# A feed-forward layer's low-rank product made feature-major, with its rows in (rank, expert) order and one turned gate tile per group

**Profile.** How to read it: one execution, slowest core, us unless ns; L and a number is a source line. 1 busy time by engine, 2 the same in 40 slices (tenths; PEclk the granted TensorE clock), 3 DMA queues, 4 the chain that set the end, 5 groups by cost and what they waited for, 6 DMA issues and landing times.

```text
span 1187.6 us, 22283 instructions
## 1 busy us (share of the span) xinstructions
PE 1165.7 (98%) x7668; PEld 958.2 (81%) x7668; DVE 890.3 (75%) x1693; ACT 434.9 (37%) x688; POOL 468.4 (39%) x278
## 2 busy tenths in 40 slices
PE   5999999999999999999999999999999999999998
PEld 4788888888888888888888888888888888888887
DVE  7878777877777787777777777777777777786653
ACT  4543324343333334345433334343334334441110
POOL 5552435344344434366443444242535344520000
PEclk9999999999999999999999999999999999999999
DMA  7411222222222222232112222122222222100001
GB/s 251 159 61 33 73 56 55 73 54 53 68 55 70 55 54 55 61 114 78 43 44 70 56 53 64 46 69 54 73 55 55 58 67 55 61 24 20 35 36 54
DMA packets 155867, 76.29 MB, mean 64 GB/s; under 512 B 139056, under 2 KB 139184, under 8 KB 155696
## 3 DMA queue, kind: packets, MB, share of 16 engines
q1 hardware_dynamic: 120032, 69.07, 20.5%
q10 hardware_dynamic: 35024, 4.54, 2.3%
q0 software_dynamic: 768, 2.10, 0.6%
HBM read 55.92 MB, written 4.19 MB: 51 GB/s over the span
## 4 chain that ended last, share of the span: by engine, by line
PE 92%; DVE 3%; POOL 1%; SPq 1%; ACT 1%; issue 1%; DMA 1%; ACTq 0%; DVEq 0%
PE proj_ps L1168 16%; PE proj_ps L1170 15%; PE proj_ps L1169 15%; PE y_ps L1168 11%; PE y_ps L1170 11%; PE y_ps L1169 11%; PE attn_ps L1434 6%; PE soft_ps L1353 6%; PE attn_ps L1184 1%; SPq L351 1%; PE soft_ps L1303 1%; POOL swapped L497 1%; DMA resid<-x_dram 1%; DVE stats L796 1%; PE soft_ps L1401 0%
## 5 line engine op out<-in xcount | busy, mean ns | idle before, releaser
L497 POOL TENSOR_TENSOR swapped<-swapped,sin_t 128x512 f32<-128x512 f32 x160 | 234.4, 1466 | 530.6 <-ACT swapped L634 530.6
L1168 PE MATMUL proj_ps<-x_hi,wq_hi 128*128 128x512 f32 x512 | 207.5, 405 | 0.2 <-DVE x_lo L826 0.2
L1168 PE MATMUL y_ps<-wo_hi,o_hi 128*128 128x512 f32 x512 | 200.7, 392 | 0.3 <-DVE resid L894 0.3
L1170 PE MATMUL proj_ps<-x_hi,wq_lo 128*128 128x512 f32 x512 | 200.5, 392 | 0.0
L1169 PE MATMUL proj_ps<-x_lo,wq_hi 128*128 128x512 f32 x512 | 199.7, 390 | 0.0
L1170 PE MATMUL y_ps<-wo_hi,o_lo 128*128 128x512 f32 x512 | 199.5, 390 | 0.0
L1169 PE MATMUL y_ps<-wo_lo,o_hi 128*128 128x512 f32 x512 | 199.4, 389 | 0.0
L729 ACT CAST o_hi<-attn_ps 128x512 fp32r<-128x512 f32 x128 | 68.7, 588 | 301.5 <-PE attn_ps L1434 301.5
L894 DVE SCALAR_TENSOR_TENSOR resid<-y_ps,gate_gain,resid 128x512 f32<-128x512 f32 x128 | 95.3, 745 | 77.7 <-PE y_ps L1170 77.6
L633 ACT COPY swapped<-proj_ps 64x512 f32<-64x512 f32 x160 | 93.3, 583 | 139.5 <-PE proj_ps L1170 138.1
L861 DVE TENSOR_TENSOR q_rot<-proj_ps,swapped 128x512 f32<-128x512 f32 x128 | 88.4, 690 | 44.0 <-DVE proj_ps L845 25.0
(11 more groups left out here) (132 smaller groups left out, 1870.5 us busy)
## 6 DMA issues: line engine op xcount, KB each, us to landing
raw<-wo_dram SPq DMA_DIRECT2D x32, 512.0 KB, 3.4
raw<-wq_dram SPq DMA_DIRECT2D x30, 512.0 KB, 3.3
raw<-wkv_dram SPq DMA_DIRECT2D x15, 512.0 KB, 3.3
v_tok<-straight SPq DMA_DIRECT2D x372, 16.0 KB
prob_t<-straight SPq DMA_DIRECT2D x336, 16.0 KB, 1.8
raw<-ctx_t_dram SPq DMA_DIRECT2D x8, 512.0 KB, 5.9
out_dram<-q_rot SPq DMA_DIRECT2D x16, 256.0 KB, 2.0
prob_t<-straight ACTq DMA_DIRECT2D x240, 16.0 KB, 1.9
```

The lines of the kernel that those rows point to most:

```text
L497: nc.gpsimd.tensor_tensor(swapped[:, u % 2, :], swapped[:, u % 2, :], sin_t[:, g * GROUP:(g + 1) * GROUP], ALU.mult).then_inc(sin_done, 1)
L1168: nc.tensor.matmul(ps, l_hi, r_hi, start=begin and i == 0, stop=False)
L1170: done = nc.tensor.matmul(ps, l_lo, r_hi, start=False, stop=end and i == len(parts) - 1)
```

**Timings so far.**

| | before |
|---|---|
| median of 3 runs | 1189.73 us |
| profiled execution, its own time | 1189.51 us |
| its span in the trace | 1187.6 us |
| TensorE (PE) busy | 1165.7 us, 98% |
| VectorE (DVE) busy | 890.3 us, 75% |
| ScalarE (ACT) busy | 434.9 us, 37% |
| GpSimd (POOL) busy | 468.4 us, 39% |
| chain that ended last, share of PE | 92% |
| granted TensorE clock, mean | 1.00 |

**Task.**

```python
q = einsum('bsd,rd->bsr', x, Wq_w)            # x: layer-normed tokens, router width 16
scores = einsum('bsr,er->bse', q, keys)       # 64 experts
top_vals, top_idx = top_k(scores, 16)
top_w = softmax(top_vals)
gate = sum(one_hot(top_idx, 64) * top_w[..., None], axis=-2)
z = einsum('bsd,nd->bsn', x, A_w)             # n = expert * 8 + rank, 512 columns
z_gated = z * gate, one gate per expert
out = einsum('bsn,on->bso', z_gated, B_w) * 2.0
x = x + tanh(g_ffn) * out
```

**Patch.** The low-rank product becomes feature-major: 128 of A's 512 rows are the stationary operand, a group's 512 tokens stream, and the product is four banks per group, features on the partitions. A's columns are reordered to (rank, expert) when they are split, and B's rows when they are loaded, so that each bank of 128 rows is two ranks of all 64 experts. The gates are written twice side by side, turned once per group (four transposes), copied to SBUF, and multiply every bank in place in PSUM; `turn_bottleneck` is gone. The gated bank is split in PSUM's own layout into high and low parts that `expand` takes directly. The router's high and low parts stand side by side in one stationary of 32 columns, which takes two matmuls per chunk and not three, and the keys stand twice. B comes in 32 DMAs and not two, after the values' moves; the keys' load becomes two. The order of all calls behind the last attention iteration is new: a group's `expand` calls now run among the next group's `bottleneck` calls.

```diff
@@ -250,23 +251,44 @@
 
         a_hi, a_lo = c_hi[:, :, 0:N_B], c_lo[:, :, 0:N_B]
         b_hi, b_lo = c_hi[:, :, N_B:N_B + E], c_lo[:, :, N_B:N_B + E]
-        router_raw = raw[:, 0, 0:EC * P].rearrange("p (c n) -> p c n", c=EC)
-        router_hi, router_lo = wkv_hi[:, 0, :, :], wkv_lo[:, 0, :, :]
-        route = k_rot[0:ROUTER, 0:GROUP]
+
+
+        router_raw = raw[:, 0, 0:EC * ROUTER].rearrange("p (c n) -> p c n", c=EC)
+        router = wkv_hi[:, 0, :, :]
+        router_hi, router_lo = router[:, :, 0:ROUTER], router[:, :, ROUTER:2 * ROUTER]
+        route = k_rot[0:2 * ROUTER, 0:GROUP]
         logits, struck = [swapped[:, 0, i * GT * EXPERTS:(i + 1) * GT * EXPERTS].rearrange("p (t e) -> p t e", t=GT)
                           for i in range(2)]
         weight = swapped[:, 1, 0:GT * EXPERTS].rearrange("p (t e) -> p t e", t=GT)
         logits_flat = swapped[:, 0, 0:GT * EXPERTS]
...
-        gate = v_tok[:, 0:GT, :].rearrange("p t d -> p (t d)").rearrange("p (k t e) -> p k t e", k=2, t=GT)
-        z_gate = straight
         tile_out = q_rot
 
+
+
+        gate = [v_tok[:, i * GT:(i + 1) * GT, :] for i in range(2)]
+        gate_rows = [straight[:, i, :] for i in range(2)]
+        z_hi = [w[:, :, :, :].rearrange("p k c n -> p (k c n)").rearrange("p (c n) -> p c n", c=EC) for w in (wq_hi, o_hi)]
...
@@ -324,10 +346,21 @@
         def _(sp):
             def load_piece(h, j):
                 chunks, cols = piece_cols(j)
+                if h == HALVES and j >= 2:
+
+                    rows = b_t.rearrange("(e r) c n -> r e c n", r=RANK)
+                    span = P // RANK
+                    for m in chunks_of(j):
+                        for r in (2 * m, 2 * m + 1):
+                            for c in range(EC):
+                                at = (r % 2) * EXPERTS + c * span
+                                sp.dma_start(two_chunks(piece_raw[h][j])[at:at + span, m % 2, :], rows[r, :, c, :]
+                                             ).then_inc(piece_landed[j], 16)
+                    return
                 if h < HALVES:
                     src = ctx_t.rearrange("(c p) t -> p c t", p=P)[:, chunks, h * HT + cols.start:h * HT + cols.stop]
                 else:
-                    src = (a_t if j < 2 else b_t)[:, chunks, :]
+                    src = a_t[:, chunks, :]
                 sp.dma_start(two_chunks(piece_raw[h][j]), src).then_inc(piece_landed[j], 16)
...
@@ -385,7 +418,7 @@
                 load_piece(h, 1)
                 sp.wait_ge(wo_lo_ready[0], it + 1)
                 if ending:
-                    sp.dma_start(router_raw, router_t).then_inc(router_landed, 16)
+                    sp.dma_start(router_raw, router_t[:, :, 0:ROUTER]).then_inc(router_landed, 16)
                 else:
                     load_wkv(0)
...
@@ -404,8 +437,8 @@
                     sp.wait_ge(piece_lo_ready, h * PIECES + 4)
                     load_wo(1, 0)
                 else:
+                    move_values(it, 1)
                     load_piece(h, 3)
-                    move_values(it, 1)
                     sp.wait_ge(router_lo_ready, 1)
                     load_piece(h, 2)
...
@@ -476,8 +509,10 @@
 
             def piece_part(h, j):
                 chunks, cols = piece_cols(j)
-                weights_lo(c_lo[:, chunks, cols], two_chunks(piece_raw[h][j]), c_hi[:, chunks, cols],
-                           piece_hi_ready, piece_lo_ready, h * PIECES + j + 1)
+                src, hi, lo = two_chunks(piece_raw[h][j]), c_hi[:, chunks, cols], c_lo[:, chunks, cols]
+                if h == HALVES and j < 2:
+                    src, hi, lo = expert_major(src), rank_major(hi), rank_major(lo)
+                weights_lo(lo, src, hi, piece_hi_ready, piece_lo_ready, h * PIECES + j + 1)
 
             def gather(half, g):
...
@@ -641,7 +679,27 @@
 
             def copy_route(k):
                 act.wait_ge(route_done, k + 1)
-                nc.scalar.copy(route, proj_ps[2][0:ROUTER, :]).then_inc(route_copied, 1)
+                nc.scalar.copy(route, proj_ps[2][0:2 * ROUTER, :]).then_inc(route_copied, 1)
+
+            def copy_gates(k):
+                act.wait_ge(gates_turned, k + 1)
+
+                if k == 0:
+                    act.wait_ge(probs_moved, moves(HALVES * INNER - 1, TICKS - 1) * MOVED)
+                if k == 1:
+                    act.wait_ge(v_moved, (NIT * GROUPS - 1) * MOVED)
+                if k >= 2:
+                    act.wait_ge(z_gated, (k - 1) * EC)
+                nc.scalar.copy(gate_rows[k % 2], soft_ps[:, :]).then_inc(gates_copied, 1)
+
+            def bottleneck_hi(k, m):
+                act.wait_ge(z_gated, k * EC + m + 1)
+                if k == 1 and m == 0:
+
+                    act.wait_ge(y_done, FFN_TILES * KVH)
+                if k >= 2 and m == 0:
+                    act.wait_ge(ffn_done, (k - 1) * GT)
+                nc.scalar.copy(z_hi[k % 2][:, m, :], proj_ps[(k * EC + m) % 2][:, :]).then_inc(z_hi_ready, 1)
 
             def gate_exponential(k):
...
@@ -734,7 +792,8 @@
             act.dma_start(gain[:, :], gains).then_inc(gain_landed, 16)
             act.dma_start(raw[:, 0, :], wkv[0:P, :]).then_inc(wkv_landed, 16)
             act.dma_start(eye[:, :], ident).then_inc(small_landed, 16)
-            act.dma_start(keys_sb[:, :], keys_t).then_inc(small_landed, 16)
+            for part in range(2):
+                act.dma_start(keys_sb[part * ROUTER:(part + 1) * ROUTER, :], keys_t).then_inc(small_landed, 16)
             act.wait_ge(gain_landed, 16)
             nc.scalar.activation(gate_gain[:, 0:2], gain[:, :], ACT.Tanh).then_inc(tanh_ready, 1)
...
@@ -761,25 +820,30 @@
                     iteration(half, g + (half * KVH + 1), m=g + half * INNER)
                 iteration(half, half * KVH + LAST, closing=True)
 
+            copy_gates(0)
             turned_hi(5, 2)
             turned_hi(5, 3)
-            act.wait_ge(y_done, FFN_TILES * KVH)
-            for i in range(FFN_TILES):
-                k, r = divmod(i, GT)
+            for m in range(3):
+                bottleneck_hi(0, m)
+            copy_route(1)
+            bottleneck_hi(0, 3)
+            gate_exponential(1)
+            for k in range(1, FFN_GROUPS):
                 more = k + 1 < FFN_GROUPS
-                if r == 0 and more and k > 0:
+                copy_gates(k)
+                if more:
                     turned_hi(5 + k, 0)
                     turned_hi(5 + k, 1)
-                act.wait_ge(z_turned, i + 1)
-                if i >= 2:
-                    act.wait_ge(ffn_done, i - 1)
-                nc.scalar.copy(o_hi[:, i % 2, 0, :], soft_ps[:, :]).then_inc(z_hi_ready, 1)
-                if r == 0 and more and k > 0:
+                bottleneck_hi(k, 0)
+                bottleneck_hi(k, 1)
+                if more:
                     turned_hi(5 + k, 2)
                     turned_hi(5 + k, 3)
-                if r == 1 and more:
+                bottleneck_hi(k, 2)
+                if more:
                     copy_route(k + 1)
-                if r == 2 and more:
+                bottleneck_hi(k, 3)
+                if more:
                     gate_exponential(k + 1)
 
         @block.vector
...
@@ -934,27 +998,22 @@
                 dve.wait_ge(gate_step, k * GATE_STEPS + 4)
                 nc.vector.reciprocal(row_inv[:, 0:GT], row_sum[:, 0:GT]).then_inc(gate_step, 1)
                 dve.wait_ge(gate_step, k * GATE_STEPS + 5)
-                nc.vector.tensor_tensor(gate[:, k % 2], weight, per_row(row_inv[:, 0:GT], EXPERTS),
+                twice = [P, GT, 2, EXPERTS]
+                nc.vector.tensor_tensor(gate[k % 2].rearrange("p t (u e) -> p t u e", u=2),
+                                        weight.unsqueeze(2).to_broadcast(twice),
+                                        row_inv[:, 0:GT].unsqueeze(2).unsqueeze(3).to_broadcast(twice),
                                         ALU.mult).then_inc(gate_step, 1)
-                dve.wait_ge(gate_step, k * GATE_STEPS + 6)
-
-            def gate_bottleneck(i):
-                dve.wait_ge(z_done, i + 1)
-
-                if i == 0:
-                    dve.wait_ge(probs_moved, moves(HALVES * INNER - 1, TICKS - 1) * MOVED)
-                if i == 1:
-                    dve.wait_ge(v_moved, (NIT * GROUPS - 1) * MOVED)
-                if i >= 2:
-                    dve.wait_ge(z_turned, i - 1)
-                nc.vector.tensor_tensor(z_gate[:, i % 2, :].rearrange("p (e r) -> p e r", r=RANK),
-                                        proj_ps[i % 2][:, :].rearrange("p (e r) -> p e r", r=RANK),
-                                        per_row(gate[:, (i // GT) % 2, i % GT, :], RANK), ALU.mult).then_inc(z_gated, 1)
-
-            def bottleneck_lo(i):
-                dve.wait_ge(z_hi_ready, i + 1)
-                nc.vector.tensor_tensor(o_lo[:, i % 2, 0, :], soft_ps[:, :], o_hi[:, i % 2, 0, :].bitcast(F32),
-                                        ALU.subtract).then_inc(z_lo_ready, 1)
+
```

(214 more changed lines are left out.)

**After the run.** New time over old: 0.9929, so faster.

The changed kernel takes 1181.24 us (median of 4 runs, 1180.37 to 1182.11), the kernel before 1189.79 us in the same comparison (4 runs, 1189.28 to 1190.29). The ratio is 0.9929, with a 95% interval of 0.9917 to 0.9941: 8.5 us faster, at 7 to 10 us by that interval.

The account below looks back on a forecast made before the run. TensorE was taken to bound the feed-forward. From 1189.7 us, 10.5 us of removed steps and idle spots came off and 4.5 us of new waits were added: 1183.7 us, between 1180.0 and 1187.5 us.

Parts of the forecast that it names:

- TensorE is the bound there: Feed-forward: TensorE busy 9.60 us in a typical 10 us, one matmul following another every 0.23 us.
- The steps that go: Feed-forward on TensorE: 16 transpose sets become 4, saving 6.0 us; 16 fewer router matmuls save 3.7 us.
- The two idle spots of 0.4 us: TensorE idle time expected to go, as more products lie between the turned tiles: 0.8 us saved.
- the new waits of TensorE: TensorE waiting to turn gates that hang on VectorE's chain: 2.5, 1.5 and 0.5 us, together 4.5 us.
- VectorE's chain from a group's last bank to the next gates: Gating, high and low parts, choice of experts and softmax steps on VectorE: about 9.0 us with latencies.
- the choice of experts: Part of VectorE's chain: estimated 4.7 us from 16 small operations of 0.21 us, their loads and two wide ones.
- The softmax steps behind it: End of VectorE's chain: four wide steps of 0.42 us with a reciprocal, 2.0 us.
- the rest would hide: Gates in PSUM, the split, the last group and B's loads should hide behind products, adding no time.
- The danger that was named: Last attention iteration: A's split and B's loads delay ScalarE; TensorE stands 8 us or more, giving 1192 us; slower overall 0.07.

**Why the prediction was right in direction and 2.5 us off in size.**

- The forecast was 1183.7 us, 1180.0 to 1187.5 us, and faster; measured are 1181.24 us. Main cause of the outcome: TensorE bounds the feed-forward almost without a gap, and the change takes 48 transposes and 16 router matmuls off it. With the router's 16 matmuls put back alone the kernel took 1185.13 us (3.9 us more), with 12 sets of transposes put back alone 1186.60 us (5.4 us more), with both 1190.52 us, which is the kernel before's time (ratio 1.0006, 0.9996 to 1.0015).
- That TensorE is the bound there was right: in the part from the last attention tick's scores to the last output it was busy 131.11 of 132.00 us before and 121.11 of 123.01 us after.
- The steps that go were priced at 6.0 us for transposes and 3.7 us for the router, 9.7 us; TensorE's busy time fell by 10.0 us (what the other 0.3 us are is not shown). One step of the router is 0.23 us and one set of transposes 0.50 us, by the traces of the runs that put them back.
- The two idle spots of 0.4 us before the turned tiles did go, as forecast: no wait of TensorE stands there after.
- The step that failed is the term of the new waits of TensorE, 4.5 us. Measured are 1.9 us, 2.6 us less, which is about the whole error of 2.5 us. The forecast had waits of 2.5, 1.5 and 0.5 us for the gates of groups two, three and four; they were 1.1, 0 and 0 us; the third group's gates were ready under 0.1 us before TensorE came to them. VectorE's chain from a group's last bank to the next gates was put at 9.0 us and took 7.8 us, since the choice of experts took 3.4 and not 4.7 us: its 16 small operations were added at their full length, and in the chain four of 0.21 us take 0.59 us. The softmax steps behind it took 2.3 and not 2.0 us, because the last one writes the gates twice and takes 0.70 us. Where a wait is a difference of two sums of about 8 us, an error of 1.2 us in one halves it or takes it away.
- That the rest would hide was wrong by one wait of 0.75 us, for the first group's gates. SyncE needs 0.46 us for most of B's 32 small DMAs and 16.1 us for all, so that B's last part lands 1.65 us after ScalarE wants it; GpSimd's split of B then runs beside VectorE's softmax step, which took 2.07 in place of 0.42 us. With B laid out beforehand and loaded by two DMAs (and the keys by one) the step took 0.42 us, the wait was gone and the kernel took 1179.55 us. So the forecast's 4.5 us stand against 1.1 us for the waits that it named, and 0.75 us came from one that it did not.
- The danger that was named was ScalarE's list held up in the last attention iteration by the strided split of A and by B's small loads, for 8 us or more of TensorE. Both were there. ScalarE took 2.2 us and not 1.05 us for each half of A, GpSimd 3.0 us and not 2.4 us, and TensorE had no wait in that time; B's loads held ScalarE for 1.65 us. But ScalarE's exponential for the first gates started 12.6 us after the last tick's scores, and 12.8 us after them with B in two loads, so it came no later for the small loads. What the late B cost, 0.75 us, came through GpSimd's split and VectorE, far from the 8 us of the forecast.
- The Trainium skill, page "SBUF — State Buffer", section "Who interferes with whom", says that a VectorE instruction with two inputs in SBUF contends with a GpSimd instruction that reads SBUF, that the port pair which the two share is an exclusive lock, and that the order of issue decides which one blocks. The traces agree. The softmax step with both inputs in SBUF took 2.07 us beside GpSimd's split and 0.42 us without. The subtraction before it took 2.49 us with the router's matmuls put back, 1.28 us in the kernel before, 1.27 us with B in two loads, and 0.41 us where it started before the split. In each of the four cases the VectorE step had started behind a GpSimd instruction of 2.4 us and ended 0.28 us after it. The attention's low parts, which read one input in PSUM, kept their 0.68 us each beside the same split.
- The sum by measured terms, in the part from the last attention tick's scores to the last output: 10.0 us of TensorE work gone, 1.0 us more idle time (0.9 to 1.9 us), 9.0 us in all. In the forecast's terms that is 10.9 us gone (it had 10.5 us) and 1.9 us of new waits (it had 4.5 us). The spans differ by 7.4 us only, because the changed kernel's profiled execution reached this part 1.3 us later, and 0.3 us more stands behind it; the medians differ by 8.5 us.

**What to carry to other kernels.**

Where one engine is busy almost without a gap, count its steps before and after: those that went were worth about their full length in the time here (3.9 us for 3.7 us of router matmuls, 5.4 us for 6.0 us of transposes), and the new order and layout, with the steps put back, were worth nothing. Take the length of a chain of small operations from its first start to its last end in the timeline, not from the sum of their durations, above all when a wait is the difference of two long sums. And when one load is cut into many small ones, count the issuing engine's time for each; a split on GpSimd held up whichever VectorE step with two SBUF operands started behind it, in all six traces, and TensorE waited where that step took over 2 us and not where it took 1.3 us.

**What was not expected of the hardware.**

- One DMA of 32 KB cost SyncE 0.42 us of issuing and 0.04 us between two; a few took longer, one 1.45 us, and all 32 took 16.1 us (1046.67 to 1062.81 us). The changed kernel's chain from 1037 us on:

```profile
1061.28 0.42 SPq L357
1061.75 0.42 SPq L357
```

- TensorE's first matmuls ran at 0.43 us a step and later ones at 0.23 us, and the point of the change was not the same in each execution, with the same matmuls in this part and the granted clock shown as 1.00 throughout. Kernel before, then the changed kernel, timeline of TensorE:

```profile
16.18 0.63 PE L1169 MATMUL proj_ps<-c_lo,wkv_hi 128*128 128x512 f32 x1
16.61 0.49 PE L1170 MATMUL proj_ps<-c_hi,wkv_lo 128*128 128x512 f32 x1
...
17.69 0.39 PE L1169 MATMUL proj_ps<-c_lo,wkv_hi 128*128 128x512 f32 x1
17.92 0.40 PE L1170 MATMUL proj_ps<-c_hi,wkv_lo 128*128 128x512 f32 x1
```

```profile
18.26 0.63 PE L1245 MATMUL proj_ps<-c_lo,wkv_hi 128*128 128x512 f32 x1
18.69 0.63 PE L1246 MATMUL proj_ps<-c_hi,wkv_lo 128*128 128x512 f32 x1
19.12 0.82 PE L1260 MATMUL attn_ps<-eye,norm 128*128 128x128 f32 x4
...
20.00 0.39 PE L1245 MATMUL proj_ps<-c_lo,wkv_hi 128*128 128x512 f32 x1
20.23 0.39 PE L1246 MATMUL proj_ps<-c_hi,wkv_lo 128*128 128x512 f32 x1
```

The first attention scores start at 32.37 us before and 33.29 us after; in the traces of the changed kernel with the router's matmuls put back, with the transposes put back, with B in two loads, and with router and transposes put back, the first scores start at 32.80, 32.15, 32.46 and 33.48 us, behind the same matmuls. So up to 1.3 us of a difference between two traces can be the start's, and what sets the moment stays open. This is why the feed-forward is measured here from the last attention tick's scores on.
